# Four bursts of zero products left out of the last quarter of a decoder layer

### Which function is being tuned?

```python
x = _layernorm(x + _L0_attn_ref(x, norm_w, wq, wk, wv, wo, qA, qB, ...))   # 16 heads of 128, window 64, LoRA of rank 16
x = _layernorm(x + _L0_xattn_ref(8, 128, 256, time_decay, time_first, x, ctx_2048))  # WKV scan over 128 steps
x = _layernorm(x + _L0_ffn_ref(x, gate_cp, up_cp, down_cp))                 # silu(gate) * up, 256 -> 1024 -> 256
```

### What was edited?

The four calls of `keep_busy` behind unit 29 (8, 14, 12 and 3 products) are left out, and with them the three `claim` calls in their arguments; each bank's next writer claims it again by itself. The three calls at the head of the program (26, 5 and 6 products) stay.

```diff
             turn_probs(30)
             out_project(29)
             probs_v(30)
-            keep_busy(8, claim("gate", 0))
             x2_to_features(0)
             turn_probs(31)
             out_project(30)
@@
             down(1)
             down(2)
             gate_up(5)
-            keep_busy(14, wo_bank[0])
             gate_up(6)
             gate_up(7)
             down(3)
             down(4)
             y_to_tokens(1)
-            keep_busy(12, claim("gate", IB))
             down(5)
             down(6)
-            keep_busy(3, claim("gate", IB))
             x2_to_features(1)
             down(7)
             gate_up(8)
```

### What does the profiler show before the change?

How to read it: one execution, slowest core, us unless ns; L and a number is a source line. 1 busy time by engine, 2 the same in 40 slices (tenths; PEclk the granted TensorE clock), 3 DMA queues, 4 the chain that set the end, 5 groups by cost and what they waited for, 6 DMA issues and landing times.

```text
span 402.2 us, 7414 instructions
## 1 busy us (share of the span) xinstructions
PE 380.0 (94%) x2532; PEld 346.2 (86%) x2532; DVE 279.4 (69%) x499; ACT 257.8 (64%) x642; POOL 249.3 (62%) x223
## 2 busy tenths in 40 slices
PE   8787999999999999999999999999998999899992
PEld 8676999999999999999899998999988778798882
DVE  2658586767878666548857699876894689776335
ACT  5569677787777767667767879878655385123220
POOL 0577749577676758656647589867832279642421
PEclk9989899999999999999999999999999999899998
DMA  8956264646632200051643524362100000000101
GB/s 263 331 190 255 81 254 138 251 124 237 233 131 71 68 2 29 10 194 42 209 124 131 167 88 129 123 203 64 44 10 2 0 2 0 2 0 2 52 2 52
DMA packets 13861, 43.34 MB, mean 108 GB/s; under 512 B 1600, under 2 KB 5568, under 8 KB 12288
## 3 DMA queue, kind: packets, MB, share of 16 engines
q1 hardware_dynamic: 11264, 29.63, 21.8%
q0 software_dynamic: 1728, 12.58, 9.5%
q10 hardware_dynamic: 832, 0.66, 0.6%
HBM read 29.23 MB, written 13.63 MB: 107 GB/s over the span
## 4 chain that ended last, share of the span: by engine, by line
PE 81%; DVE 5%; issue 4%; ACT 3%; POOL 3%; DMA 2%; SPq 0%; POOLq 0%; DVEq 0%; ACTq 0%
PE ring L373 14%; PE ring L375 14%; PE ring L374 14%; PE to_bank L497 7%; PE s_bank L480 7%; PE wo_bank L373 4%; PE wo_bank L374 4%; PE wo_bank L375 4%; PE to_bank L489 3%; DMA early<-in_w_qkv_dram 2%; PE s_bank L477 2%; PE ring L421 2%; PE ring L469 1%; PE ring L468 1%; PE ring L408 1%
## 5 line engine op out<-in xcount | busy, mean ns | idle before, releaser
L1448 POOL TENSOR_TENSOR turned<-turned,cst 128x512 f32<-128x512 f32 x64 | 82.0, 1285 | 35.4 <-ACT turned L717 34.1
L1046 DVE TENSOR_TENSOR ring<-ring,cst 128x512 f32<-128x512 f32 x64 | 44.4, 694 | 33.8 <-ACT turned L717 33.6
L1459 POOL TENSOR_TENSOR unit_bufs<-unit_bufs,row_inv 128x512 f32<-128x512 f32 x32 | 35.4, 1108 | 39.5 <-DVE row_inv L1097 39.5
L373 PE MATMUL ring<-xt_hi,wset 128*128 128x512 f32 x128 | 52.7, 412 | 2.6 <-issue 1.7
L374 PE MATMUL ring<-xt_lo,wset 128*128 128x512 f32 x128 | 50.8, 397 | 0.0
L375 PE MATMUL ring<-xt_hi,wset 128*128 128x512 f32 x128 | 50.8, 397 | 0.0
L716 ACT ACTIVATE turned<-ring 64x512 f32<-64x512 f32 x64 | 38.0, 594 | 16.9 <-PE ring L375 16.4
L738 ACT ACTIVATE unit_bufs<-s_bank,neg_max 128x128 f32<-128x128 f32 x128 | 45.0, 370 | 0.7 <-DVE neg_max L1090 0.7
L1055 DVE TENSOR_TENSOR unit_bufs<-ring,turned 128x512 f32<-128x512 f32 x64 | 43.5, 682 | 0.4 <-POOL turned L1448 0.3
L1454 POOL TENSOR_TENSOR wset<-early,wset 128x512 fp32r<-128x512 f32 x31 | 41.0, 1331 | 3.6 <-ACT wset L730 2.2
L752 ACT ACTIVATE ot_hi<-to_bank 128x512 fp32r<-128x512 f32 x32 | 19.1, 598 | 34.1 <-PE to_bank L497 32.9
(11 more groups left out here) (215 smaller groups left out, 1059.6 us busy)
## 6 DMA issues: line engine op xcount, KB each, us to landing
stash<-wset SPq DMA_DIRECT2D x6, 1536.0 KB, 5.7
wset<-stash POOLq DMA_DIRECT2D x6, 1536.0 KB, 7.7
early<-in_w_qkv_dram SPq DMA_DIRECT2D x8, 512.0 KB, 4.0
stash<-wset SPq DMA_DIRECT2D x6, 512.0 KB, 2.9
wset<-stash POOLq DMA_DIRECT2D x6, 512.0 KB, 4.2
early<-in_w_qkv_dram SPq DMA_DIRECT2D x8, 256.0 KB, 3.5
early<-in_w_o_dram SPq DMA_DIRECT2D x8, 256.0 KB, 2.8
early<-in_lora_b_dram SPq DMA_DIRECT2D x9, 192.0 KB, 2.5
```

What stands on the lines that cost most here:

```text
L373: pe.matmul(dst, lh, rh, start=first, stop=False, skip_group_check=True)
L1046: v.tensor_tensor(bank, bank, rope_cos[m].unsqueeze(1).to_broadcast([P, GB, T]), ALU.mult).then_inc(cos_done, 1)
L1448: gp.tensor_tensor(turned[m][:, :, :], turned[m][:, :, :], rope_sin[m].unsqueeze(1).to_broadcast([P, GB, T]), ALU.mult).then_inc(turned_re ...
```

### What were the times without the change?

| | |
|---|---|
| median of 3 runs (lowest, highest) | 402.23 us (401.58, 403.91) |
| the profiled execution, its span | 403.97 us, 402.2 us |
| mean granted TensorE clock | 0.982 |
| TensorE (PE) busy | 380.0 us, 94% |
| VectorE (DVE) busy | 279.4 us, 69% |
| ScalarE (ACT) busy | 257.8 us, 64% |
| GpSimd (POOL) busy | 249.3 us, 62% |
| chain that ended last | PE 81%, DVE 5%, issue 4%, ACT 3%, POOL 3% |
| passes of `keep_busy` (L408) | 102 into wo_bank, 46 into ring |

### Faster or slower?

The kernel now needs 1.2% more time.

The changed kernel took 407.14 us (median of 4 runs, 405.92 to 408.0) against 401.9 us of the kernel before (median of 4, 401.27 to 403.91). The ratio is 1.0119, with a 95% interval of 1.0071 to 1.0168: 5.2 us slower by the medians. The traced execution of the changed kernel took 406.43 us, with a span of 404.6 us.

What follows compares the result with a forecast made beforehand. The prediction took the path to leave TensorE at three places for normalisations and the scan, with the bursts only holding up the clock. Slow stretches of +1.7, +0.4 and +1.0 us sum to +3.1: 405.3 us, range 402.6 to 408.2.

Steps and rivals of the forecast that it cites:

- The zero products were on no path: At all four bursts behind unit 29: they only fill waits, so removing 8.5 us of work gives back about nothing.
- Behind the first gap a new slow stretch, +1.7 us: Ahead of x2_to_features(0): about 3.2 us idle, then half clock, delaying unit 31's out projection and the second group's scan, +1.7 us.
- Behind the second gap +0.4 us: Ahead of gate_up(7): idle time grows from 1.82 to about 4.9 us; the clock falls there already, so only +0.4 us.
- Behind the third gap +1.0 us: Ahead of x2_to_features(1): 3.5 us idle, up to +1.7 us, taken as +1.0 for a less full fall and some slack.
- The sum, +3.1 us: Whole kernel: the slow stretches behind the three gaps together add 3.1 us, giving 405.3 us.
- The strongest way to a faster kernel: Clock survives first and third gaps; earlier down products shift gate_up(7)'s wait, so its slow stretch is partly slept through: 401.4 us.

### Why was the prediction right in direction and short in size?

The main cause: with the bursts gone TensorE stands still for 3.2, 4.9 and 3.2 us at three places, ahead of x2_to_features(0), gate_up(7) and x2_to_features(1) (the first, second and third gap below), and behind each the granted clock is 0.50 to 0.51 for 3.4, 6.8 and 3.4 us. Real products run at half speed there, and they stand on the path to the end. Against the trace of the kernel before in which the clock did not fall behind unit 29, the three places cost 1.36, 2.28 and 1.1 us in the second trace of the changed kernel; that is 4.7 us, and the spans differ by 405.0 - 400.4 = 4.6 us. The medians differ by 5.24 us (407.14 against 401.9) and, measured again, by 4.75 us.

- **The zero products were on no path, so leaving out their 8.5 us would give back nothing.** Right. The scan between x1_to_channels(1) and gate_up(7) took 22.8 us and the norm between y_to_tokens(1) and x2_to_features(1) 7.2 us in all eight traces, with bursts or without. The chain of waits of the kernel before does lead through the third and fourth bursts, but only because TensorE reached the end of the last one at the moment at which ScalarE's x_raw was ready.
- **Behind the first gap a new slow stretch, +1.7 us.** Right, a little less. With this burst alone left out the kernel's median rose from 402.22 to 404.09 us, and the way from x2_to_features(0) to x1_to_channels(1) grew by 16.18 - 14.64 = 1.54 us; in the full change 1.34 to 1.36 us, since 0.7 of the 3.4 us at the lower clock went by before the products started (clock down at 304.6, first product at 305.33 us). The delay passed whole through the out projection of unit 31, its norm and the scan.
- **Behind the second gap +0.4 us, because there the clock falls already.** This is the step that failed. One trace was taken for what the kernel always does. A second trace of the same kernel shows the same wait (1.87 against 1.82 us), the clock at 1.00 behind it, and y_to_tokens(1) 5.74 us after the start of gate_up(7) and not 7.28. The first traced execution took 403.97 us, the second 402.15 us; 10 of 31 timed executions lie at 403.94 us and above with a mean clock of 0.982 or 0.983, 21 at 402.75 and below with 0.987 to 0.993; the two traced ones have 0.982 and 0.988. If the two levels are told apart by this stretch, as in the two traced ones, it comes in about one execution in three. With the second burst alone left out, 8 of 10 executions lie at 403.93 us and above, and the median rises from 402.22 to 404.19 us. The median execution of the kernel before does not have the stretch, and against that one the long gap costs 7.98 - 5.74 = 2.2 us, not 0.4. The difference, 1.8 us, is about what the predicted 405.3 us lacks to the 407.14 and 406.79 us measured (1.8 and 1.5 us).
- **Behind the third gap +1.0 us, part of it hidden.** Right: the idle time was 3.17 us where 3.5 was forecast, and the stretch behind it cost 1.1 us in the full change, 0.9 us with these two bursts alone left out (45.1 against 44.2 us). In the kernel before, gate_up(8) waits 0.35 us for VectorE's xt_lo; the slower down(7) fills that wait first.
- **The sum, +3.1 us.** Against the first trace it came out exactly: 404.6 - 402.2 us of span, and 0.7 us by which the changed kernel's execution happened to reach x2_to_features(0) sooner. That exactness is luck: the three terms were 1.3, 0.7 and 1.1 us where 1.7, 0.4 and 1.0 were forecast, and the misses cancel. It was also the sum for the wrong execution to compare with. The range, up to 408.2 us, held the result.
- **The strongest way to a faster kernel, the clock surviving the first and third gaps.** It did so in none of the traces: two with all bursts left out, and one each with the first burst, and with the third and fourth, left out alone.

Filling the wait ahead of gate_up(7) with seven more zero products is the test in the other direction. The wait went to 0.28 us, no slow stretch followed, and no execution of ten took over 402.81 us; the median stayed (402.28 against 402.22 us). The trace alone proves little, since the clock also stayed up behind the unfilled wait in three traces of four; the ten times count for more. If one in three executions of the unchanged kernel lies at the higher level, ten in a row without one would come by chance in (21/31)^10 = 2% of cases (4% if all ten upper executions are dealt at random over the 41 of both kernels).

Open is what decides whether a wait of 1.8 us lets the clock fall: it did so in one of four traces with that wait. Open, too, is where the untraced executions lose their time when the second burst alone is left out. The one traced, at 402.14 us, was the quickest of ten: it lacks one of two slow stretches near 22 and 40 us, far ahead of the change, which both traces of the kernel before and both of the full change have. Of the other nine, five have a mean clock of 0.982 to 0.984, like the executions of the kernel before at 404 us, and three have 0.978, which would fit the 6.8 us stretch that both traces of the full change have behind the second gap; no trace shows it.

### What carries over to other kernels?

Work that is on no path can still hold up the clock for the work behind it. Before such a filler is taken out, measure each idle gap that it would leave and price the stretch behind it at half speed, counting only the products that stand there and the slack that they meet: here a 3.4 us stretch cost 0.9 to 1.5 us. Before a slow stretch in one trace is booked as already paid, look at the times: a kernel whose executions fall in two groups (here 402 and 404 us) has traces of two kinds, and the sum has to start from the median one.

### What did the runs show of the hardware that was not expected?

The clock's answer to the same wait differs from one execution to the next. Behind 1.82 us of idle time it fell to 0.51 for 3.4 us in one trace of the kernel before; behind 1.87, 1.82 and 1.84 us in three other traces (the kernel before again, the one without the first burst, the one without the third and fourth) it stayed at 1.00. Over all eight traces:

| TensorE's wait | clock fell |
|---|---|
| 1.39 to 1.40 us, ahead of x2_to_features(0) | in 0 of 5 |
| 1.65 to 1.66 us, near 16 us | in 0 of 8 |
| 1.82 to 1.87 us, ahead of gate_up(7) | in 1 of 4 |
| 2.17 to 2.23 us, near 22 and 38 us | in 13 of 16 |
| 3.17 to 4.94 us, the gaps of the bursts left out | in 9 of 9 |

Not every fall comes within the wait: behind the 2.23 us wait of the kernel before the products start again at 22.11 us and the clock is down only from about 22.8 us.

A slow stretch between products was either 3.4 or 6.8 us long. The 4.9 us wait was followed by 3.4 us at the lower clock in the kernel without the second burst alone, and by 6.8 us, of which 1.8 to 1.9 us went by before the first product, in both traces of the full change.

Products of zeros were enough to keep the clock up: behind the first burst and the 1.39 to 1.40 us of waiting after it the granted clock was 1.00 in five traces, and in the three traces without that burst it was 0.51 or 0.52. The Trainium skill (TensorE: Matmul & The Clock Gate, "HAM oscillation") tells of a kernel whose clock drops in waits for DMA between groups of products; here the waits were for VectorE and ScalarE, and the clock fell to 0.50 and 0.51 in the same way.
